# A third bank for the products behind the row maxima, and one bank for the products with v, in a fused attention and mixture-of-experts kernel

## Chip, cores and metric

The kernel runs on 1 core of a Trainium2 chip. The metric is the device time of one execution in microseconds (us), the median of the runs; lower is better.

## The reference

The input x has 8 batches of 256 tokens and 128 features. Cut to what matters:

```python
# attention: H = 16 heads of 8 features each
q, k, v = x @ Wq + bq, x @ Wk, x @ Wv
scores = einsum('bhqd,bhkd->bhqk', q, k) / sqrt(8) - slopes[h] * positions[k]
scores = where(causal, scores, -1e9)
out = einsum('bhqk,bhkd->bhqd', softmax(scores), v)
x1 = layernorm(x + out @ Wo + bo)
# feed forward: 2 rounds; each token picks 2 of 6 experts, and 2 shared experts always run
x = layernorm(x1 + ffn(x1))
```

Only the attention part is touched by the change.

## The kernel before

Every engine has its own instruction stream, written out by hand, and semaphores tie the streams together. After a start (loads, projections of q, k, v, maxima of batch 0) TensorE goes through eight calls of `batch(b, ...)` (lines 1386 to 1432), one for each batch; I call them loop 0 to loop 7. Then come eight steps of feed forward, two rounds for each of four groups of 512 tokens.

The softmax is done in two passes. In loop b, TensorE makes two kinds of scores:

- scores for the maxima of batch b + 1, twelve units k = 0 to 11, which I call M0 to M11 (`scores_for_max`, lines 1244 to 1266). Each writes a causal mask (L1263) and then one product of 512 columns (L1265) into a PSUM bank; VectorE reduces the bank to maxima (L866). M0, M3, M6 and M9 have a mask of 512 columns and the others one of 256. Two banks, 0 and 1, take turns, so a unit waits until VectorE is done with the unit two before it (L1255).
- scores for the exponentials of batch b, four units SE0 to SE3 (`scores_for_exp`, L1274 and L1278), which contain the maxima as extra rows, and so need all twelve maxima of batch b. ScalarE turns them into probabilities (L680, two instructions a unit, `exps`), GpSimd zeroes what lies above the diagonal (L552, two instructions a unit, `causal_select`), and TensorE multiplies with v, PV0 to PV3 (`product_with_v`, L1292 and L1296).

PV0 to PV3 write alternately to banks 5 and 6, and ScalarE copies each result to SBUF (L687, `copy_av`). A product with v waits for the copy of the product two before it (L1286).

At the end of a loop the maxima of the next batch are split in two by VectorE (`split_m`, L873 and L875), transposed by TensorE into the second half of bank 6 (`transpose_m`, L1307, here TM), copied by ScalarE (`copy_m`, L696) and put into the score operands by four DMAs on the SP queue (L365), before the next loop's SE0 can start.

The rest of a loop finishes the batch before: TensorE transposes its attention output (TO0 and TO1, L1318), VectorE normalises it (L881 and L885), TensorE transposes it back (TN, L1324) and projects it (L1330), VectorE adds the residual, takes moments (L892 to L906) and, a loop later, does the layer norm (L911). In loop 1 alone, GpSimd also adds the output bias to x, in four operations of a whole group (L564), one behind each unit's two selects. In loop 4 VectorE first does five small splits of router weights (L1032 to L1037), ahead of its first reduction.

The order on TensorE in a regular loop before is

```
M0 PV3(of b-1) M1 M2 TO0 SE0 M3 M4 SE1 M5 TO1 PV0 M6 M7 SE2 TN M8 M9 PV1 M10 project M11 SE3 TM PV2
```

VectorE takes the twelve reductions in order, with the normalising operations behind the fourth and the seventh, then the split, the residual and the moments. ScalarE's order in a regular loop is copy of PV3, exponentials of unit 0 and 1, copy of PV0, exponentials of unit 2, the copy of TN, copy of PV1, exponentials of unit 3, `copy_m`, copy of PV2.

Of the kernel before, what the change touches and what calls it, by code (L numbers as in the profile page):

```python
# [28 lines left out]
ALU = mybir.AluOpType  # L29
ACT = mybir.ActivationFunctionType  # L30
AX = mybir.AxisListType

P = 128
B, S, D = 8, 256, 128
H, HD = 16, 8
# [5 lines left out]
U = 4  # L41
HU = H // U
NBANK = 3 * U
NST = 3
ROWS_QK = 3 * HU * HD
ROWS_MAX = ROWS_QK + 2 * HU
# [17 lines left out]
def program(nc, x, Wq, bq, Wk, Wv, Wo, bo, router_W, router_b, gate_bias, exp_Wup, exp_bup, exp_Wg, exp_bg,  # L64
# [3 lines left out]
    with ctx:  # L68
# [6 lines left out]
        banks = ctx.enter_context(nc.psum_tensor("banks", [P, 8, 512], F32))  # L75
# [61 lines left out]
        v_st = [sba(f"v_st{p}", [P, TB, H, 32]) for p in range(2)]  # L137
# [3 lines left out]
        probs = [sba(f"probs{r}", [P, HU * S + HU * P]) for r in range(2)]  # L141
        o_t = [sba(f"o_t{p}", [P, U, S]) for p in range(2)]
# [85 lines left out]
        max_done = sem("max_done")  # L228
# [3 lines left out]
        mT_copied = sem("mT_copied")  # L232
# [8 lines left out]
        ot_copied = sem("ot_copied")  # L241
# [72 lines left out]
        def wait(eng, s, value):  # L314

            if not isinstance(value, int) or value > 0:
                eng.wait_ge(s, value)
# [14 lines left out]
                eng.sem_inc(s, 1)  # L332


        max_bank = [banks[:, 0, :], banks[:, 1, :]]
        exp_bank0 = banks[:, 2:4, :].rearrange("p a c -> p (a c)")
        exp_bank1 = banks[:, 4, :]
        av_bank = [banks[:, 5, 0:S], banks[:, 6, 0:S]]
        mT_bank = banks[0:2 * H, 6, S:2 * S]
        mT_first = banks[0:2 * H, 0, 0:S]  # L340
        misc = banks[:, 7, :]

# [4 lines left out]
        up_bank = [banks[:, 3, :], banks[:, 5, :]]  # L347
        down_bank = [banks[:, 6, :], banks[:, 7, :]]
        half_bank = [banks[:, 7, :], banks[:, 6, :]]

        def qkv_banks(g):

# [287 lines left out]
        def _(act):  # L640
# [41 lines left out]
            def copy_av(b, p, u):  # L682
                n = 4 * b + u
                wait_from_1(act, av_done, n + 1)
                if u == 0:
                    wait_from_1(act, oT_done, 2 * (b - 1))
                act.copy(o_t[p][:, u, :], av_bank[u % 2]).then_inc(ot_copied, 1)  # L687

            def copy_m(b):

# [111 lines left out]
            for half in range(2):  # L802
# [3 lines left out]
                for t in range(TB * half, TB * half + TB):  # L806
                    last = act.activation(squares[:, t, :], y_sum[1][:, t, :], ACT.Square, scale=float(D) ** -0.5, accum_out=ms[:, t:t + 1])
# [3 lines left out]
        def _(dve):  # L811
# [44 lines left out]
            def maxima(b, k):  # L856
                u, part = divmod(k, 3)
                dve.wait_ge(s_done, NBANK * b + k + 1)
                if k == 0:
                    wait(dve, m_lo, b)  # L860
                if part == 0:
                    dst, heads = m_neg[:, 0, HU * u:HU * u + HU], HU
                else:
                    h0 = HU * u + 2 * (part - 1)
                    dst, heads = m_neg[:, 1, h0:h0 + 2], 2
                dve.tensor_reduce(dst, max_bank[k % 2].rearrange("p (h k) -> p h k", h=heads), AX.X, ALU.max, negate=True).then_inc(max_done, 1)  # L866

            def split_m(b):
                dve.wait_ge(max_done, NBANK * (b + 1))
                wait(dve, mT_done, b)  # L870
# [110 lines left out]
            def batch(b, behind, last):  # L981


                for k in range(NBANK):
                    if not last:
# [181 lines left out]
            for half, tiles in enumerate(halves):  # L1167
                dve.wait_ge(half_scaled, half + 1)
                dve.wait_ge(half_rms, half + 1)
                for t in range(tiles.start, tiles.stop):  # L1170
                    last = dve.scalar_tensor_tensor(out=x_end[q][:, t, :], in0=y_end[q][:, t, :], scalar=rms_inv[:, t:t + 1], in1=x1[:, g * GT + t, :], op0=ALU.mult, op1=ALU.add)
                last.then_inc(half_xend, 1)
                dve.wait_ge(half_xend, half + 1)
                for t in range(tiles.start, tiles.stop):
                    last = dve.bn_stats(stats2[:, t, :], x_end[q][:, t, :])
                last.then_inc(half_bn, 1)
                dve.wait_ge(half_bn, half + 1)
                for t in range(tiles.start, tiles.stop):
                    last = dve.bn_aggr(mv2[:, t, :], stats2[:, t, :])
# [10 lines left out]
        def _(pe):  # L1190
# [53 lines left out]
            def scores_for_max(b, k):  # L1244


                p = b % NST
                u, part = divmod(k, 3)
                if k == 0:
                    pe.wait_ge(st_in[p], 16 * (1 + HU) * (b // NST + 1))  # L1250
                    if b < NST:
                        pe.wait_ge(const_in[p], 16 * HU)
                        pe.wait_ge(ones_set, p + 1)

                wait(pe, max_done, NBANK * b + k - 1)  # L1255
                if b == 1 and k == 0:
                    pe.wait_ge(mT_copied, 1)
                bank = max_bank[k % 2]
                if part == 0:
                    first, heads, width, q0 = HU * u, HU, P, 0  # L1260
                else:
                    first, heads, width, q0 = HU * u + 2 * (part - 1), 2, S, P
                pe.matmul(bank.rearrange("p (h k) -> p h k", h=heads)[:, :, width - P:width], ident_bf[:], causal_bf[:, 0:heads, :],  # L1263
                          start=True, stop=False, skip_group_check=True)
                pe.matmul(bank.rearrange("p (h k) -> p h k", h=heads), q_st[p][0:ROWS_MAX, u, q0:q0 + P], k_st[p][0:ROWS_MAX, first:first + heads, 0:width],  # L1265
                          start=False, stop=True, skip_group_check=True).then_inc(s_done, 1)
# [14 lines left out]
            def product_with_v(b, p, u):  # L1281
                n = 4 * b + u
                r = u % 2
                if u == 0:
                    pe.wait_ge(v_ready, b + 1)
                wait(pe, ot_copied, n - 1)  # L1286
                if u == 3:

                    pe.wait_ge(mT_copied, min(b + 2, B))
                pe.wait_ge(sel_done, 2 * n + 1)  # L1290
                for j in range(HU):
                    pe.matmul(av_bank[r][32 * j:32 * j + 32, :], v_st[p][:, 0, U * j + u, :], probs[r][:, S * j:S * j + S],  # L1292
                              start=True, stop=False, skip_group_check=True, tile_position=(0, 32 * j))
                pe.wait_ge(sel_done, 2 * n + 2)
                for j in range(HU):
                    last = pe.matmul(av_bank[r][32 * j:32 * j + 32, P:S], v_st[p][:, 1, U * j + u, :], probs[r][:, HU * S + P * j:HU * S + P * j + P],  # L1296
                                     start=False, stop=True, skip_group_check=True, tile_position=(0, 32 * j))
                last.then_inc(av_done, 1)

            def transpose_m(b):  # L1300
                pe.wait_ge(m_lo, b + 1)
                wait(pe, mT_copied, b)

                wait(pe, ot_copied, 4 * b - 2)
                bank = mT_bank if b else mT_first
                for t in range(TB):
                    last = pe.transpose(bank[:, P * t:P * t + P], m_split[:, t, :].bitcast(F32), ident[:])  # L1307
                last.then_inc(mT_done, 1)
# [77 lines left out]
            def batch(b, p, first, last):  # L1386


                def maxima(*ks):
                    if not last:  # L1390
                        for k in ks:
                            scores_for_max(b + 1, k)

                maxima(0)
                if last:
                    transposes(0)
                if not first:
                    product_with_v(b - 1, 1 - p, 3)
                maxima(1, 2)
                if not first:  # L1400
                    transpose_o(b - 1, 1 - p, 0)
                scores_for_exp(b, 0)
                if last:
                    keep_warm(WARM_LAST, ident_bf[:], 1)
                maxima(3, 4)
                scores_for_exp(b, 1)
                maxima(5)
                if last:
                    pe.wait_ge(rw_split, 5)
                    gates(0)  # L1410
                if not first:
                    transpose_o(b - 1, 1 - p, 1)
                product_with_v(b, p, 0)
                maxima(6, 7)
                scores_for_exp(b, 2)
                if last:
                    transposes(1)
                if not first:
                    transpose_norm(b - 1)
                maxima(8, 9)  # L1420
                product_with_v(b, p, 1)
                maxima(10)
                if not first:
                    project(b - 1)
                maxima(11)
                scores_for_exp(b, 3)
                if last:
                    weights_t(0)
                    gates(1)
                if not last:  # L1430
                    transpose_m(b + 1)
                product_with_v(b, p, 2)
# [6 lines left out]
            for half in range(2):  # L1439
                for n in range(4):  # L1440
                    last = pe.transpose(banks[:, 5 + half, P * n:P * n + P], up_w[:, 4 * half + n, :], ident[:])
                last.then_inc(upT_done, 1)
            pe.transpose(banks[:, 4, 0:2 * E + NS + 1], b_rows[:], ident[0:2 * E + NS + 1, 0:2 * E + NS + 1]).then_inc(bcol_done, 1)
            for half in range(2):
                pe.wait_ge(upT_copied, half + 1)
                for n in range(4):
                    e = 4 * half + n
                    last = pe.matmul(banks[:, 5 + half, P * n:P * n + P], up_t[:, e, :], gate_w[:, min(e, E), :])
                last.then_inc(wg_made, 1)
            pe.wait_ge(bcol_copied, 1)  # L1450
            for e in range(N):
                col = e if e < E else E + e
                last = pe.matmul(banks[:, 4, e:e + 1], gate_w[:, min(e, E), :], b_cols[:, col:col + 1])
# [140 lines left out]
```

## Time and profile before

| what | value |
|---|---|
| median of 3 runs | 325.22 us (325.21 to 327.62) |
| the profiled execution's own time | 325.52 us |
| its span in the trace | 323.5 us |
| TensorE busy | 300.2 us (93% of the span) |
| VectorE busy | 228.9 us (71%) |
| ScalarE busy | 146.9 us (45%) |
| GpSimd busy | 166.9 us (52%) |
| loops 0 to 7 in the trace | about 36 to 152 us |

In the profile PE is TensorE, PEld its weight load, DVE VectorE, ACT ScalarE, POOL GpSimd and SP the queue that issues most of the DMAs. The span lies 2.0 us below the execution's own time; that part is outside the trace.

### The profile page before, as it was taken

How to read it: one execution, taken by the hardware profiler on the slowest of the kernel's cores; microseconds unless marked ns; L12 is line 12 of the kernel's file. 1: busy time of each engine (PE TensorE's matmuls, PEld its weight loads, DVE VectorE, ACT ScalarE, POOL GpSimd, SP SyncE). 2: the span in 40 equal slices, each digit the busy share in tenths (PEclk: the TensorE clock that was granted, in tenths of full speed). 3: DMA queues.
4: the chain of work that ended last, by engine and by line, in shares of the span. 5: the costliest groups of instructions: out<-in, count | busy, mean ns of one | idle time of the engine just before them, and what ended most of it. 6: DMA issues, size and time to landing. Idle time of an engine off the chain costs nothing.

```text
span 323.5 us, 6341 instructions
## 1 busy us (share of the span) xinstructions
PE 300.2 (93%) x2232; PEld 238.5 (74%) x2248; DVE 228.9 (71%) x534; ACT 146.9 (45%) x297; POOL 166.9 (52%) x250
## 2 busy tenths in 40 slices
PE   7989899989989999999989999999999999999970
PEld 3867556666766676677778888989889888877760
DVE  3567865878796878759666486684966849657685
ACT  3633365545636456558433434535326353261410
POOL 4960165854536355474362573726646274586714
PEclk9999999999999999999999999999999999999995
DMA  6766685040313120000514050140502206042111
GB/s 185 232 203 214 195 328 167 3 136 28 105 23 98 42 63 5 2 5 5 195 43 155 2 176 22 46 151 2 197 2 98 98 5 196 0 132 99 34 32 32
DMA packets 27540, 30.38 MB, mean 94 GB/s; under 512 B 3026, under 2 KB 18998, under 8 KB 27510
## 3 DMA queue, kind: packets, MB, share of 16 engines
q1 hardware_dynamic: 27012, 29.75, 28.5%
q8 instruction: 18, 0.29, 0.4%
q10 hardware_dynamic: 498, 0.23, 0.3%
q14 instruction: 12, 0.10, 0.1%
HBM read 22.27 MB, written 7.50 MB: 92 GB/s over the span
## 4 chain that ended last, share of the span: by engine, by line
PE 65%; DVE 12%; issue 8%; SPq 5%; POOL 5%; ACT 2%; DMA 1%; POOLq 0%; DVEq 0%; ACTq 0%
PE banks L1335 20%; PE banks L1382 12%; PE banks L1265 7%; PE banks L1292 4%; PE banks L1263 4%; POOL silu_w L621 4%; PE banks L1274 3%; DVE m_neg L866 3%; PE banks L1278 2%; PE banks L1318 2%; PE banks L1296 2%; PE banks L1368 1%; PE banks L1324 1%; DVE hid_w L1062 1%; PE banks L1236 1%
## 5 line engine op out<-in xcount | busy, mean ns | idle before, releaser
L1335 PE MATMUL banks<-f_hi,up_gate 128*128 128x512 f32 x256 | 97.4, 418 | 2.0 <-DVE hid_w L1062 1.1
L866 DVE TENSOR_REDUCE m_neg<-banks 128x2 f32<-128x512 f32 (+1 forms) x96 | 64.5, 687 | 25.6 <-PE banks L1265 24.7
L621 POOL TENSOR_TENSOR silu_w<-silu,wb_sb 128x512 f32<-128x512 f32 x48 | 62.4, 1315 | 20.7 <-ACT silu L775 15.7
L680 ACT ACTIVATE probs<-banks 128x1024 f32<-128x1024 f32 x64 | 48.4, 808 | 34.1 <-PE banks L1274 34.1
L775 ACT ACTIVATE silu<-banks,gate_b 128x512 f32<-128x512 f32 x64 | 43.5, 684 | 44.5 <-PE banks L1335 32.2
L1062 DVE SCALAR_TENSOR_TENSOR hid_w<-banks,b_cols,silu_w 128x512 f32<-128x512 f32 x48 | 35.8, 747 | 36.7 <-POOL silu_w L621 34.6
L1335 PEld LDWEIGHTS banks<-f_hi,up_gate 128*128 128x128 f32 x256 | 48.3, 189 | 13.2 <-DVE hid_w L1062 3.9
L1382 PEld LDWEIGHTS banks<-down_w,hid_w 128*128 128x128 f32 x384 | 50.1, 191 | 3.9
L1382 PE MATMUL banks<-down_w,hid_w 128*128 128x128 f32 x384 | 50.5, 275 | 0.0
L1335 PE MATMUL banks<-f_lo,up_gate 128*128 128x512 f32 x128 | 50.1, 392 | 0.0
L550 POOL TENSOR_TENSOR step<-step 1x1 f32<-1x1 f32 x64 | 11.7, 183 | 67.6 <-ACT probs L680 67.6
L1265 PE MATMUL banks<-k_st,q_st 104*128 104x512 f32 x96 | 45.8, 514 | 0.0
L552 POOL TENSOR_SCALAR_AFFINE_SELECT probs<-probs 128x512 f32<-128x512 f32 x64 | 40.0, 625 | 0.0
L611 POOL TENSOR_TENSOR hid_sum<-hid_s 128x512 f32<-128x512 f32 x7 | 9.1, 1295 | 44.9 <-DVE hid_s L1062 44.9
L1263 PE MATMUL banks<-causal_bf,ident_bf 128*128 128x256 bf16 (+1 forms) x83 | 25.5, 307 | 1.9 <-DVE m_neg L866 1.8
L1335 PEld LDWEIGHTS banks<-f_lo,up_gate 128*128 128x128 f32 x128 | 24.4, 190 | 2.3
L1274 PE MATMUL banks<-q_st,k_st 112*128 112x256 f32 x128 | 21.8, 293 | 0.1
L1263 PEld LDWEIGHTS banks<-causal_bf,ident_bf 128*128 128x128 bf16 x96 | 9.3, 97 | 16.8 <-issue 9.4
L1274 PEld LDWEIGHTS banks<-q_st,k_st 112*128 112x128 f32 x128 | 18.4, 190 | 3.5 <-issue 2.7
L1292 PE MATMUL banks<-probs,v_st 128*32 128x256 f32 x256 | 20.4, 391 | 0.0
L687 ACT COPY o_t<-banks 128x256 f32<-128x256 f32 x32 | 12.0, 374 | 18.2 <-PE banks L1296 18.1
L1265 PEld LDWEIGHTS banks<-k_st,q_st 104*128 104x128 f32 x96 | 19.2, 200 | 0.1
(177 smaller groups left out, 477.6 us busy)
## 6 DMA issues: line engine op xcount, KB each, us to landing
wb_sb<-w_rows SPq DMA_DIRECT2D x48, 256.0 KB, 4.4
q_st<-qk_rows SPq DMA_DIRECT2D x8, 384.0 KB
k_st<-qk_rows SPq DMA_DIRECT2D x32, 96.0 KB
x_sb<-in_L_attn_x_dram SPq DMA_DIRECT2D x4, 256.0 KB, 4.1
qk_rows<-qk_parts SPq DMA_DIRECT2D x2, 512.0 KB, 3.1
qk_rows<-qk_parts SPq DMA_DIRECT2D x1, 1024.0 KB, 4.5
qk_rows<-xb_sb SPq DMA_DIRECT2D x1, 1024.0 KB, 4.8
qk_rows<-x SPq DMA_DIRECT2D x1, 1024.0 KB, 5.2
```

The source lines that it names most:

```text
L552: pool.affine_select(out=v, in_=v, compare_op=ALU.is_ge, fill=0.0, base=0, pattern=[[0, HU], [1, P]], channel_multiplier=-1).then_inc(sel_ ...
L621: pool.tensor_tensor(silu_w[e % 2][:], silu[e % 2][:], wb_sb[s % 2][:, e, :], ALU.mult).then_inc(silu_w_done, 1)
L680: act.activation(probs[r][:, lo:lo + w], bank, ACT.Exp).then_inc(exp_done, 1)
L775: act.activation(silu[u % 2][:], gate_bank[u % 2], ACT.Silu, bias=gate_b[:, e:e + 1]).then_inc(silu_done, 1)
L866: dve.tensor_reduce(dst, max_bank[k % 2].rearrange("p (h k) -> p h k", h=heads), AX.X, ALU.max, negate=True).then_inc(max_done, 1)
L1062: dve.scalar_tensor_tensor(out=dst[:], in0=up_bank[u % 2], scalar=up_b, in1=factor[:], op0=ALU.add, op1=ALU.mult).then_inc(hid_done, 1)
L1263: pe.matmul(bank.rearrange("p (h k) -> p h k", h=heads)[:, :, width - P:width], ident_bf[:], causal_bf[:, 0:heads, :], start=True, stop=Fa ...
L1265: pe.matmul(bank.rearrange("p (h k) -> p h k", h=heads), q_st[p][0:ROWS_MAX, u, q0:q0 + P], k_st[p][0:ROWS_MAX, first:first + heads, 0:width],
L1274: last = pe.matmul(exp_bank0[:, S * j:S * j + S], k_st[p][0:ROWS_EXP, HU * u + j, 0:P], q_st[p][0:ROWS_EXP, u, :])
L1292: pe.matmul(av_bank[r][32 * j:32 * j + 32, :], v_st[p][:, 0, U * j + u, :], probs[r][:, S * j:S * j + S], start=True, stop=False, skip_gro ...
L1335: last = pe.matmul(bank, w, f[s % NF][:], start=(k == 0), stop=(k == 2))
L1382: last = pe.matmul(bank[:, P * t:P * t + P], tile[:, P * t:P * t + P], w, start=(first and opens), stop=last_one, skip_group_check=True)
```

## The change

- The scores for the maxima go through three banks, 0, 1 and 6, so a unit waits until VectorE is done with the unit three before it. Batch 0, and the first two units of batch 1, still use two banks.
- All products with v go to bank 5 (in the last loop they still alternate), so a product with v waits for the copy of the product just before it.
- The transposed maxima move from the second half to the first half of bank 6. A unit that uses bank 6 is so behind the copy of the transposed maxima, which gives M2 of each loop from the second on a wait; PV3 loses its wait for the same copy.
- The scores for the maxima stand one slot sooner in TensorE's order.

The order after is

```
M0 M1 PV3(of b-1) M2 M3 TO0 SE0 M4 M5 SE1 M6 TO1 PV0 M7 M8 SE2 TN M9 M10 PV1 M11 project SE3 TM PV2
```

No instruction of any engine is added or removed but for waits.

```diff
-        max_bank = [banks[:, 0, :], banks[:, 1, :]]
+        max_bank = [banks[:, 0, :], banks[:, 1, :], banks[:, 6, :]]
...
-        mT_bank = banks[0:2 * H, 6, S:2 * S]
+        mT_bank = banks[0:2 * H, 6, 0:S]
...
+        def bank_of_max(b, k):
+
+            return max_bank[k % 2 if b == 0 else k % NMAX]
+
+        def bank_of_av(b, u):
+
+            return av_bank[u % 2 if b == B - 1 else 0]
...
-                wait(pe, max_done, NBANK * b + k - 1)
-                if b == 1 and k == 0:
-                    pe.wait_ge(mT_copied, 1)
-                bank = max_bank[k % 2]
+                ring = 2 if b == 0 or b == 1 and k < 2 else NMAX
+                wait(pe, max_done, NBANK * b + k + 1 - ring)
+                if b == 1 and k == 0 or b > 1 and k == 2:
+                    pe.wait_ge(mT_copied, b)
+                bank = bank_of_max(b, k)
...
-                wait(pe, ot_copied, n - 1)
-                if u == 3:
-
-                    pe.wait_ge(mT_copied, min(b + 2, B))
+                if b == B - 1 and u:
+                    pe.wait_ge(ot_copied, n - 1)
+                    if u == 1:
+                        pe.wait_ge(mT_copied, B)
+                else:
+                    wait(pe, ot_copied, n)
...
             def transpose_m(b):
                 pe.wait_ge(m_lo, b + 1)
                 wait(pe, mT_copied, b)
-
-                wait(pe, ot_copied, 4 * b - 2)
...
-                maxima(0)
+                maxima(0, 1)
...
-                maxima(1, 2)
+                maxima(2, 3)
...
-                maxima(3, 4)
+                maxima(4, 5)
                 scores_for_exp(b, 1)
-                maxima(5)
+                maxima(6)
...
-                maxima(6, 7)
+                maxima(7, 8)
...
-                maxima(8, 9)
+                maxima(9, 10)
                 product_with_v(b, p, 1)
-                maxima(10)
+                maxima(11)
                 if not first:
                     project(b - 1)
-                maxima(11)
                 scores_for_exp(b, 3)
```

## Rows read from the trace of the kernel before

**Rows 1.** The page's head: span and number of instructions.

```profile
span 323.5 us, 6341 instructions
```

**Rows 2.** Waits in loops 1 to 6: who for whom, total us, times, longest.

```profile
PEld banks L1307 <- DVE m_split L875: 3.7, 7, 0.7
...
PEld banks L1324 <- DVE o_norm L885: 1.1, 6, 0.2
```

**Rows 3.** Timeline of TensorE, loops 4 to 5: start, us, work, idle before and releaser.

```profile
105.71 0.64 PE L1274 MATMUL banks<-q_st,k_st 112*128 112x256 f32 x4
...
108.75 0.64 PE L1292 MATMUL banks<-probs,v_st 128*32 128x256 f32 x8
...
110.62 0.71 PE L1274 MATMUL banks<-q_st,k_st 112*128 112x256 f32 x4
...
111.57 0.39 PE L1263 MATMUL banks<-causal_bf,ident_bf 128*128 128x512 bf16 x1
...
112.04 0.28 PE L1263 MATMUL banks<-causal_bf,ident_bf 128*128 128x256 bf16 x1
...
112.54 0.71 PE L1274 MATMUL banks<-q_st,k_st 112*128 112x256 f32 x4
...
119.38 0.61 PE L1330 MATMUL banks<-wo,o_norm_t 128*128 128x128 f32 x4
...
119.83 0.27 PE L1263 MATMUL banks<-causal_bf,ident_bf 128*128 128x256 bf16 x1
...
120.17 0.64 PE L1274 MATMUL banks<-q_st,k_st 112*128 112x256 f32 x4
...
121.56 0.39 PE L1307 MATMUL banks<-ident,m_split 128*32 128x128 f32 x2 [0.35 <-DVE m_split L875]
```

**Rows 4.** Timeline of VectorE at the end of loop 5: the split of the maxima.

```profile
121.10 0.18 DVE L873 CAST m_split<-m_neg 128x32 fp32r<-128x32 f32 x1
```

**Rows 5.** Timeline of ScalarE around the end of loop 4, and of GpSimd there.

```profile
106.39 1.51 ACT L680 ACTIVATE probs<-banks 128x1024 f32<-128x1024 f32 x2 [1.32 <-PE banks L1274]
107.78 0.35 ACT L696 CAST m_rows<-banks 32x256 fp32r<-32x256 f32 x1
108.34 0.37 ACT L687 COPY o_t<-banks 128x256 f32<-128x256 f32 x1 [0.21 <-PE banks L1296]
...
111.37 1.51 ACT L680 ACTIVATE probs<-banks 128x1024 f32<-128x1024 f32 x2 [1.32 <-PE banks L1274]
...
108.37 0.62 POOL L552 TENSOR_SCALAR_AFFINE_SELECT probs<-probs 128x512 f32<-128x512 f32 x1
```

**Rows 6.** Timeline around the end of loop 1, GpSimd, VectorE and TensorE.

```profile
60.23 1.28 POOL L564 TENSOR_TENSOR xb_sb<-x_sb,bo_all 128x512 f32<-128x512 f32 x1
...
61.59 0.18 DVE L873 CAST m_split<-m_neg 128x32 fp32r<-128x32 f32 x1
...
63.24 1.98 DVE L906 TENSOR_SCALAR var<-mv 128x2 f32<-128x2 f32 x1
...
63.92 1.27 POOL L564 TENSOR_TENSOR xb_sb<-x_sb,bo_all 128x512 f32<-128x512 f32 x1
...
65.87 0.28 PE L1263 MATMUL banks<-causal_bf,ident_bf 128*128 128x256 bf16 x1 [0.85 <-DVE m_neg L866]
```

**Rows 7.** Timeline in loop 7: a VectorE operation of two SBUF inputs and a select.

```profile
147.31 0.71 DVE L963 TENSOR_TENSOR sel_g<-half_sel,g_val 128x24 f32<-128x24 f32 x1
...
147.35 0.62 POOL L552 TENSOR_SCALAR_AFFINE_SELECT probs<-probs 128x512 f32<-128x512 f32 x1
```

**Rows 8.** Timeline of TensorE in loops 0, 4 and 7.

```profile
45.77 0.64 PE L1274 MATMUL banks<-q_st,k_st 112*128 112x256 f32 x4
...
47.40 0.39 PE L1307 MATMUL banks<-ident,m_split 128*32 128x128 f32 x2 [0.59 <-DVE m_split L875]
...
95.45 0.28 PE L1263 MATMUL banks<-causal_bf,ident_bf 128*128 128x256 bf16 x1 [0.48 <-DVE m_neg L866]
...
139.08 0.66 PE L1318 MATMUL banks<-ident,o_t 128*128 128x128 f32 x4 [0.49 <-ACT o_t L687]
```

More of the change, by code:

```diff
@@ L43 @@
 NBANK = 3 * U
+NMAX = 3
 NST = 3
@@ L686, in copy_av @@
                     wait_from_1(act, oT_done, 2 * (b - 1))
-                act.copy(o_t[p][:, u, :], av_bank[u % 2]).then_inc(ot_copied, 1)
+                act.copy(o_t[p][:, u, :], bank_of_av(b, u)).then_inc(ot_copied, 1)
             def copy_m(b):
@@ L865, in maxima @@
                     dst, heads = m_neg[:, 1, h0:h0 + 2], 2
-                dve.tensor_reduce(dst, max_bank[k % 2].rearrange("p (h k) -> p h k", h=heads), AX.X, ALU.max, negate=True).then_inc(max_done, 1)
+                dve.tensor_reduce(dst, bank_of_max(b, k).rearrange("p (h k) -> p h k", h=heads), AX.X, ALU.max, negate=True).then_inc(max_done, 1)
             def split_m(b):
@@ L1285, in product_with_v @@
                     pe.wait_ge(v_ready, b + 1)
-                wait(pe, ot_copied, n - 1)
-                if u == 3:
-                    pe.wait_ge(mT_copied, min(b + 2, B))
+                if b == B - 1 and u:
[4 more added lines that the diff above has]
+                    wait(pe, ot_copied, n)
                 pe.wait_ge(sel_done, 2 * n + 1)
                 for j in range(HU):
-                    pe.matmul(av_bank[r][32 * j:32 * j + 32, :], v_st[p][:, 0, U * j + u, :], probs[r][:, S * j:S * j + S],
+                    pe.matmul(bank_of_av(b, u)[32 * j:32 * j + 32, :], v_st[p][:, 0, U * j + u, :], probs[r][:, S * j:S * j + S],
                               start=True, stop=False, skip_group_check=True, tile_position=(0, 32 * j))
@@ L1295, in product_with_v @@
                 for j in range(HU):
-                    last = pe.matmul(av_bank[r][32 * j:32 * j + 32, P:S], v_st[p][:, 1, U * j + u, :], probs[r][:, HU * S + P * j:HU * S + P * j + P],
+                    last = pe.matmul(bank_of_av(b, u)[32 * j:32 * j + 32, P:S], v_st[p][:, 1, U * j + u, :], probs[r][:, HU * S + P * j:HU * S + P * j + P],
                                      start=False, stop=True, skip_group_check=True, tile_position=(0, 32 * j))
```

## The prediction

> **What bounds the kernel now.** I read the page's head first, for the span of 323.5 us [rows 1], then the waits of loops 1 to 6, then the timelines of single loops. TensorE is busy nearly all the time, and what it does per loop isn't changed, so only its waits can be won. The list of waits shows two that come back in every loop: the transpose of the maxima waits for VectorE's split, and TN waits for the normalised output [rows 2]. The timeline gives the loop its measure. I cut it at two marks, the first matmul of SE3 and that of SE0. From SE3 of loop 4 at 105.71 to SE0 of loop 5 at 110.62 are 4.91 us, from there to SE3 at 120.17 are 9.55 us, so a regular loop takes 14.46 us [rows 3]. TM starts 1.39 us behind SE3 [rows 3], and the row says that it waited.
>
> **Unit prices.** A score unit with the long mask takes 0.47 us of TensorE (111.57 to 112.04), one with the short mask 0.34 us (119.83 to 120.17), the projection 0.45 us (119.38 to 119.83) [rows 3].
>
> **The part from SE0 to SE3.** Before, it holds M3 to M11, after, M4 to M11. Between SE0 and SE1 stand two units in both. That step takes 1.92 us (110.62 to 112.54) [rows 3] and is set by ScalarE: the exponentials that must free SE1's bank start at 111.37 [rows 5], and M4 with 0.34 us would have let SE1 go at 112.38. With M4 and M5 instead of M3 and M4, TensorE is ready 0.13 us sooner, and waits 0.13 us longer: this cheaper unit brings nothing. Behind SE1, seven units become six: 0.34 us less. TN's wait goes too: M6 is now in front of TO1 and PV0, so its reduction is no longer between TO1 and the second normalisation, which then ends well over a microsecond before TN. That is 1.1 us over six loops [rows 2], 0.18 us each. Together 0.52 us, so 9.03 us.
>
> **The part from SE3 to SE0.** TM can't start before M11's reduction and the split. M11 starts at 119.83, the split at 121.10, TM at 121.56 [rows 3, 4]: 1.73 us from M11 to TM. After, the projection stands between M11 and SE3, so SE3 starts 0.34 + 0.45 = 0.79 us behind M11 instead of 0.34, and TM 0.94 us behind SE3 instead of 1.39. That wins 0.45 us. But M3, 0.47 us, now stands in this part. Net 0.02 us longer, and a regular loop takes about 13.96 us, 0.50 us less.
>
> **What the third bank does.** It lets two units be issued ahead of PV3 and M2 and M3 behind it without waiting for VectorE. M3 waits for M0's reduction, as M2 did, and comes 0.37 us later in order. It costs no engine time.
>
> **What the single bank costs.** Only PV3 can feel it. PV0, PV1 and PV2 stand whole microseconds behind the copy they now wait for. PV2's copy by ScalarE is queued behind the exponentials of unit 3 and the copy of the maxima: they start at 106.39, 107.78 and 108.34 [rows 5], in the same distances from SE3, since SE3 sets them. PV2 ends earlier after, so its copy starts as soon as the maxima's copy allows: about 107.78 + 0.35 = 108.13, 2.42 us behind SE3, or 0.1 sooner, as copies overlap. It ends some 2.75 us behind SE3, and 0.15 us for the semaphore (as an exponential's end to SE1) makes 2.9. PV3 started 3.04 us behind SE3 (108.75) [rows 3]; after, it stands 0.45 us less for TM and 0.34 us more for M1, so 2.93 us. Cost nothing, with a margin near zero. Its second half needs the select that ends at 108.99 [rows 5], 3.28 us behind SE3, and would start about 3.4. Bounds: from nothing (the copy hides) to 0.37 us a loop (the whole copy of 0.37 us shows); I take nothing, as the rows put the copy just ahead.
>
> **The moved wait for the transposed maxima.** It was in front of PV3 and is in front of M2, further back; the copy starts 2.07 us behind SE3 and M2 comes at 3.7: nothing. Queued behind M2 would be SE0 and all of the loop. The DMAs for the maxima's rows go out behind that same copy, which ScalarE's exponentials of unit 3 set and not TM, so an earlier TM doesn't hasten them; and SE0 keeps its distance from SE3 (4.93 against 4.91), so it isn't late for them either.
>
> **The loops that aren't regular.** Loop 0 has no projection and no TN. M3 waits for VectorE where M2 did, and M5's 0.34 us behind SE1 go; SE3, at 45.77 before, comes some 0.25 us sooner, and TM, 1.63 us behind it at 47.40 [rows 8], some 0.5 us sooner. M3 eats nearly all of that again, so I take 0.15 us at loop 1's SE0 (bounds 0 and 0.3).
>
> At the end of loop 1 two of VectorE's operations meet GpSimd. L906 takes 1.98 us, exactly as long as GpSimd's select and the bias operation at 63.92, and ends with it at 65.2; M2 then waits until 65.87 [rows 6]. In loop 7 a VectorE operation of two SBUF inputs takes 0.71 us beside a select of 0.62 us, and ends with it [rows 7]. So VectorE operations of such kinds wait for GpSimd's. The Trainium skill's page "SBUF — State Buffer", section "Who interferes with whom", says that such a pair of ports is taken for a whole instruction and the other engine blocks fully; by that rule the split (two SBUF inputs) would also wait for the bias operation at 60.23, and the rows neither show nor deny this, as the split came just behind it.
>
> The bias operation at 60.23 ends at 61.51, and the split starts at 61.59 [rows 6]. GpSimd runs without a gap from loop 1's SE0 on, so after the change this end moves by only 0.15 us, to 61.36, while the split would be ready at about 60.5. If it is held, TM of loop 1 starts near 61.6. That is hidden: L906 and the last bias operation move with SE3, by 0.15 + 0.52 = 0.67 us, so M3 waits until 65.87 - 0.67 = 65.20 in any case, and TM plus 3.2 us is less. M3 is 0.13 us dearer than M2, so this part loses 0.13 us.
>
> At the end of loop 3 VectorE has five small splits more, and M2 waits until 95.45 [rows 8]. After, L906 comes while the first select runs and can end between the two selects, but the splits behind it must still pass the second; I take 0.18 us won there and 0.13 lost for the dearer unit, 0.05 us.
>
> In loop 7 nothing but the first transpose is in question: TO0 at 139.08 waits for PV3's copy [rows 8]. PV3's second half was 3.49 us behind SE3 and is 3.4 then: with the transposes of x1 in front of it I take 0.15 us won. Beyond that, the feed forward follows the same chain, later work being ordered by TensorE and VectorE, and no cover is gone there.
>
> **The sum.** 0.15 (loop 0) + 6 x 0.52 (loops 1 to 6, from SE0 to SE3) = 3.27; less 3 x 0.02 for the regular parts from SE3 to SE0, less 0.13, plus 0.05, plus 0.15 gives 3.28 us. The span of 323.5 us [rows 1] becomes 320.2, the execution's own 325.52 us becomes 322.2; the median lies 0.3 us lower, at 325.22 us, and becomes 321.9 us.
>
> **The rivals.**
> - GpSimd doesn't stand in the way. If L906 slips in front of the last bias operation of loop 1, and the split isn't held either, M3's wait goes and TM plus 3.2 us decides: TM near 60.9, M3 at 64.1 instead of 65.2, 1.1 us more. Time 320.8 us. For it: L906 starts sooner relative to the selects. Against it: the row of 1.98 us [rows 6]. Chance 0.12.
> - Part of it is given back at PV3. If ScalarE's copy of PV2 ends 0.25 us later than I reckon, PV3 waits in each of seven loops, 1.75 us. Time 323.6 us. For it: my margin is 0.03 us. Against it: rows 5 leave ScalarE nothing else in front of that copy. Chance 0.24.
> - Slower: the single bank makes a round from TensorE to ScalarE and back the thing that sets the loop. PV3 would wait for the copy, TO0 for PV3's copy, SE0 for TO0. The kernel loses from the point where this is later than 0.47 us a loop (3.28 over seven). With a copy 0.6 us late it is 7 x 0.6 - 3.28 = 0.9 us slower, 326.1 us; above 0.95 us late it is beyond 1%. For it, the queue of ScalarE; against it, its idle time of 0.21 us in front of that very copy [rows 5]. Chance 0.07.
> - It doesn't do what it says: VectorE's reductions at the loop's end aren't earlier, TM still waits 0.4 us, and only TN and a unit's slot are won. Six times 0.45 us less of the gain leaves 0.6 us, 324.6 us. Chance 0.05; rows 3 and 4 show the split right behind M11 and nothing else.
>
> **How the numbers follow.** The forecast, 321.9 us, has 0.52, with its own range from 321.3 to 322.7 us (bounds of loop 0, of loops 1 and 3, and 0.1 us a loop at PV3). The range for 8 in 10 reaches to 320.6 us for the first rival and to 323.9 us for the second. One per cent, 3.25 us, is about what a measurement of this kernel can tell from no change, and the forecast lies just at it: a little over half of its chance and all of the first rival's give faster 0.42; slower by over 1% keeps 0.03 of the third rival's chance and a little for what I haven't seen, 0.05; within 1% is 0.53.
>
> **What would show it.** Right: a regular loop of 13.96 us, TM 0.94 us behind SE3, no wait of TN for o_norm, SE1 still 1.92 us behind SE0, PV3 without an idle row for o_t. Wrong: a wait of L1292 for ScalarE's copy in every loop; M units waiting for the transposed maxima; SE0 waiting for a DMA; a regular loop still near 14.4 us.

## The result and the profile after

The changed kernel takes 322.63 us (median of 6 runs, 321.32 to 323.13), the kernel before 325.71 us in the same set of runs. The ratio is 0.9889, with a 95% interval of 0.9854 to 0.9925: 1.1% faster, 3.1 us by the medians. I forecast 321.9 us from 325.22, 3.3 us less. The profiled execution has a span of 320.0 us where before had 323.5 [rows 1].

The first view is the page's head and TensorE's line.

```profile
span 320.0 us, 6364 instructions
...
PE 299.3 (94%) x2248; PEld 237.7 (74%) x2248; DVE 227.8 (71%) x534; ACT 146.5 (46%) x297; POOL 167.1 (52%) x250
```

TensorE does the same work, and the span is 3.5 us shorter. Its waits in loops 1 to 6, with TM of loop 0, say which idle time went (who for whom, total us, times, longest).

```profile
PEld banks L1317 <- DVE m_split L884: 1.3, 2, 0.9
PEld banks L1304 <- ACT o_t L696: 1.3, 5, 0.3
...
PEld banks L1308 <- POOL probs L561: 0.9, 4, 0.2
```

The wait of TM for the split was there in every loop, 3.7 us over 7 [rows 2]; the list has it in two loops only, loops 0 and 1. The wait of TN for the normalised output [rows 2] isn't in the list any more. The list still names PV3's weight loads, first half for ScalarE's copy and second half for GpSimd's select, 0.2 to 0.3 us each; what they cost is answered under "The single bank" below.

The timeline of TensorE in loops 4 to 5 answers to rows 3: SE3, TM, PV3, SE0, SE1, M11, projection, SE3, TM.

```profile
103.24 0.72 PE L1284 MATMUL banks<-q_st,k_st 112*128 112x256 f32 x4
...
104.26 0.40 PE L1317 MATMUL banks<-ident,m_split 128*32 128x128 f32 x2
...
106.29 0.64 PE L1304 MATMUL banks<-probs,v_st 128*32 128x256 f32 x8
...
108.26 0.72 PE L1284 MATMUL banks<-q_st,k_st 112*128 112x256 f32 x4
...
109.22 0.29 PE L1273 MATMUL banks<-causal_bf,ident_bf 128*128 128x256 bf16 x1
...
110.19 0.71 PE L1284 MATMUL banks<-q_st,k_st 112*128 112x256 f32 x4
...
116.45 0.28 PE L1273 MATMUL banks<-causal_bf,ident_bf 128*128 128x256 bf16 x1
...
116.81 0.61 PE L1340 MATMUL banks<-wo,o_norm_t 128*128 128x128 f32 x4
117.18 0.72 PE L1284 MATMUL banks<-q_st,k_st 112*128 112x256 f32 x4
...
118.20 0.39 PE L1317 MATMUL banks<-ident,m_split 128*32 128x128 f32 x2
```

SE3 to SE0 takes 5.02 us (103.24 to 108.26), SE0 to SE3 8.92 us (108.26 to 117.18): a regular loop of 13.94 us instead of 14.46. TM carries no wait in its row and starts 1.02 us behind SE3. Yet VectorE still sets it. This is the second half of the split in loop 5:

```profile
117.96 0.19 DVE L884 TENSOR_TENSOR m_split<-m_neg,m_split 128x32 fp32r<-128x32 f32 x1
```

It ends at 118.15, and TM starts at 118.20. TM stands these 0.05 to 0.06 us behind the split in every loop of all ten traces, whether its row has a wait or not. From M11 to TM it is 1.75 us (116.45 to 118.20), where rows 3 have 1.73: the chain over VectorE is as long as before, but the projection, which stood in front of it, now lies inside it. By M4, which follows SE0 by 0.96 us (108.26 to 109.22), I estimate that TensorE itself could have started TM only some 0.06 us sooner.

ScalarE at the end of loop 4, the queue in front of PV2's copy, answers to rows 5.

```profile
104.00 1.51 ACT L689 ACTIVATE probs<-banks 128x1024 f32<-128x1024 f32 x2 [0.98 <-PE banks L1284]
105.40 0.35 ACT L705 CAST m_rows<-banks 32x256 fp32r<-32x256 f32 x1
105.65 0.36 ACT L696 COPY o_t<-banks 128x256 f32<-128x256 f32 x1
```

PV2's copy ends at 106.01, 2.77 us behind SE3 (I had 2.75), and PV3 starts at 106.29, 0.28 us later. From M1, the unit before it, to PV3 it is 0.45 us, as from M10 to PV1 (115.21 to 115.66), where no copy is near.

The end of loop 1 answers to rows 6: VectorE's split and variance, GpSimd's bias operations, TM and M3.

```profile
59.97 1.27 POOL L573 TENSOR_TENSOR xb_sb<-x_sb,bo_all 128x512 f32<-128x512 f32 x1
...
60.28 0.99 DVE L882 CAST m_split<-m_neg 128x32 fp32r<-128x32 f32 x1
...
61.55 0.39 PE L1317 MATMUL banks<-ident,m_split 128*32 128x128 f32 x2 [0.72 <-DVE m_split L884]
...
62.74 1.62 DVE L915 TENSOR_SCALAR var<-mv 128x2 f32<-128x2 f32 x1
...
63.06 1.27 POOL L573 TENSOR_TENSOR xb_sb<-x_sb,bo_all 128x512 f32<-128x512 f32 x1
...
65.01 0.39 PE L1273 MATMUL banks<-causal_bf,ident_bf 128*128 128x512 bf16 x1
```

The split's first operation, 0.18 us before [rows 6], takes 0.99 us: it starts inside the bias operation and ends 0.03 us behind it, at 61.27. The prediction had this as a possibility, and held that it would be hidden behind L906's counterpart, which is L915 here. What it had in view was the split's operation with two inputs in SBUF; what is held here is its first operation, a cast with one, and the other one takes its 0.19 us behind it.

The trace after starts its loops 0.28 us earlier (TM of batch 0 at 33.04, before at 33.32), which isn't of the change. So stretches are compared from here on, not times of the clock.

The table holds, for each kernel, the stretches read from TensorE's timeline, in us. "Loop" is a regular one, SE0 to SE0. "1 to 2" and "3 to 4" are the parts from SE3 to SE0 at those ends, which aren't regular. "All" is from SE0 of loop 0 to SE0 of loop 7.

| kernel | SE0 to SE3 | SE3 to SE0 | loop | TM behind SE3 | 1 to 2 | 3 to 4 | all |
|---|---|---|---|---|---|---|---|
| before | 9.55 | 4.91 | 14.46 | 1.39 | 5.92 | 5.54 | 101.88 |
| the change | 8.91 | 5.02 | 13.94 | 1.02 | 6.11 | 5.68 | 98.47 |
| e1, M11 back behind projection | 9.08 | 5.39 | 14.46 | 1.39 | 6.03 | 5.64 | 100.58 |
| e2, new order, old banks | 8.91 | 5.02 | 13.93 | 1.02 | 6.69 | 6.26 | 99.45 |
| e3, new banks, old order | 9.55 | 4.93 | 14.49 | 1.39 | 4.93 | 4.93 | 100.41 |
| e4, before with M11 forward | 9.50 | 4.86 | 14.36 | 1.26 | 4.86 | 5.55 | 100.34 |
| e5, M6 in front of SE1 | 8.62 | 5.02 | 13.65 | 1.02 | 6.17 | 5.67 | 96.81 |
| e6, bias operations spread | 8.91 | 5.02 | 13.93 | 1.02 | 5.01 | 5.68 | 97.49 |
| e7, both | 8.62 | 5.02 | 13.65 | 1.02 | 5.04 | 5.68 | 95.59 |
| e8, and the router's splits moved | 8.62 | 5.02 | 13.64 | 1.02 | 5.04 | 5.03 | 95.32 |

### The profile page after: what moved, and what is told of

Same layout as the page of the kernel before. It is cut to its first block, busy times and chain, and to the rows that moved or that the text cites. A ratio compares the mean times of both kernels' runs of the same rounds, so it can differ in the third digit from the quotient of the medians.

```text
span 320.0 us, 6364 instructions
## 1 busy us (share of the span) xinstructions
PE 299.3 (94%) x2248; PEld 237.7 (74%) x2248; DVE 227.8 (71%) x534; ACT 146.5 (46%) x297; POOL 167.1 (52%) x250
## 4 chain that ended last, share of the span: by engine, by line
PE 68%; DVE 11%; issue 7%; SPq 5%; POOL 5%; ACT 2%; DMA 1%; POOLq 0%; DVEq 0%; ACTq 0%
PE banks L1345 20%; PE banks L1392 12%; PE banks L1275 6%; PE banks L1273 5%; PE banks L1284 5%; PE banks L1304 4%; POOL silu_w L630 4%; PE banks L1288 3%; PE banks L1328 2%; PE banks L1308 2%; DVE m_neg L875 2%; PE banks L1378 1%; DVE hid_w L1071 1%; PE banks L1245 1%; PE banks L1385 1%
## 5 line engine op out<-in xcount | busy, mean ns | idle before, releaser
L875 DVE TENSOR_REDUCE m_neg<-banks 128x2 f32<-128x512 f32 (+1 forms) x96 | 62.5, 686 | 22.9 <-PE banks L1275 22.3
L1275 PE MATMUL banks<-k_st,q_st 104*128 104x512 f32 x96 | 45.1, 514 | 0.0
L1273 PE MATMUL banks<-causal_bf,ident_bf 128*128 128x256 bf16 (+1 forms) x96 | 30.6, 318 | 1.2 <-DMA k_st<-qk_rows 0.5
```

The lines of the kernel that those rows point to most:

```text
L875: dve.tensor_reduce(dst, bank_of_max(b, k).rearrange("p (h k) -> p h k", h=heads), AX.X, ALU.max, negate=True).then_inc(max_done, 1)
```

## The experiments

The first four share their runs of the kernel before (median 325.49 us), the last four theirs (325.76 us). The intervals of e1 to e4 lie above that of the change and overlap each other, those of e7 and e8 lie below it, and those of e5 and e6 overlap it. So the times alone don't tell e5 or e6 from the change, nor e8 from e7; there the stretches in the table decide.

### e1: M11 behind the projection again

```diff
-                maxima(11)
                 if not first:
                     project(b - 1)
+                maxima(11)
                 scores_for_exp(b, 3)
```

> The change with one unit put back: M11 stands behind the projection again, all else as changed. My theory (the projection over M11's reduction and the split is the largest single term): TM starts 1.4 us behind SE3 instead of 1.02, in each of loops 1 to 6, so 6 x 0.37 = 2.2 us more than the change, about 324.8 us where before has 325.7, and a wait for m_split of 0.35 us in each loop. Rival (the third bank and the slots of M2 to M10 carry the gain): within 0.5 us of the change, 322.6 to 323.1 us.

Measured: 324.34 us, ratio to before 0.9959 (0.9941 to 0.9976). One unit put back takes 2.11 of the 3.41 us away that the change wins in "all", and a regular loop is back at 14.46 us. TensorE at the end of loop 5: projection, M11, SE3, TM.

```profile
118.27 0.71 PE L1340 MATMUL banks<-wo,o_norm_t 128*128 128x128 f32 x4
118.82 0.27 PE L1273 MATMUL banks<-causal_bf,ident_bf 128*128 128x256 bf16 x1
...
119.16 0.64 PE L1284 MATMUL banks<-q_st,k_st 112*128 112x256 f32 x4
...
120.54 0.39 PE L1317 MATMUL banks<-ident,m_split 128*32 128x128 f32 x2 [0.35 <-DVE m_split L884]
```

TM is 1.72 us behind M11 as in rows 3 and 4, and it waits. Measured at SE3, that is 0.37 us of the 0.53 and the part from SE0 to SE3 the other 0.16. Measured from PV1 it is one term: the projection's 0.55 us (118.27 to 118.82) stand in front of M11 again and not inside M11's chain. In front of the same unit the projection took 0.45 us before [rows 3]; right behind PV1 it takes 0.10 us more. The other moves thus net nothing in a regular loop: TN's wait is gone (TN comes 0.40 us behind SE2's second half, before 0.61), but SE1 waits 0.11 us longer (it comes 0.61 us behind the unit in front of it, before 0.50), and the projection costs 0.10 us more. The expected 324.8 of 325.7 us is a ratio of 0.9972, inside the interval near its edge. The rival falls.

### e2: the new order on the old banks

```diff
-                maxima(0)
+                maxima(0, 1)
...
-                maxima(1, 2)
+                maxima(2, 3)
```

and so on for all units as in the change, with two banks for the maxima and two for the products with v.

> The new order alone: maxima on two banks, products with v on two banks, the transposed maxima where they were. My theory: a regular loop still takes 13.9 us, as M3 and M5 find their reductions done; only where VectorE starts late (loops 0, 2 and 4) M3 must wait for M1's reduction and not M0's, 0.6 us each, 1.8 us in all: 324.4 us where before has 325.7. Rival (the third bank is needed in every loop): a regular loop of 14.2 us or more and no gain over before.

Measured: 323.95 us, ratio 0.9949 (0.9934 to 0.9964). The regular loop is that of the change, 13.93 us. So the third bank brings nothing there. It brings 0.58 us at each of the two ends where VectorE is late (6.69 against 6.11, 6.26 against 5.68). There two units wait, here M2 and M3 at the end of loop 1.

```profile
66.81 0.28 PE L1263 MATMUL banks<-causal_bf,ident_bf 128*128 128x256 bf16 x1 [0.59 <-DVE m_neg L866]
...
67.41 0.39 PE L1263 MATMUL banks<-causal_bf,ident_bf 128*128 128x512 bf16 x1
```

M3 comes 0.60 us behind M2, where 0.34 would do. The 0.6 us that I expected of loop 0 isn't there.

### e3: the new banks in the old order

The change's banks and waits, and the order of the kernel before.

> The three banks, the single bank for products with v and the moved transposed maxima, with the old order. My theory: a regular loop stays at 14.46 us or gets 0.1 us longer, since PV3 has one unit less between it and PV2's copy; loops 0, 2 and 4, where M2 waited for M0's reduction, win 0.5, 0.9 and 0.6 us. In all 1.4 to 2.0 us less than before, 323.9 us where before has 325.7. Rival (the single bank costs its whole copy in each loop): PV3 waits 0.37 us in seven loops, no gain or slower, 325.7 to 326.5 us.

Measured: 323.92 us, ratio 0.9944 (0.9927 to 0.9962). The regular loop is 14.49 us, 0.03 more than before: this is what the single bank costs, with even one unit less as cover than in the change. TN waits for the normalised output again, 0.18 us in each loop, so it was the order that took this wait away. ScalarE's copy of PV2 and PV3 on TensorE, end of loop 5:

```profile
120.97 0.38 ACT L696 COPY o_t<-banks 128x256 f32<-128x256 f32 x1 [0.21 <-PE banks L1308]
```
```profile
121.40 0.64 PE L1304 MATMUL banks<-probs,v_st 128*32 128x256 f32 x8
```

The copy ends at 121.35 and PV3 starts 0.05 us later. Both irregular ends fall to 4.93 us: in the old order the third bank takes away the whole wait for M0's reduction, since M2 no longer needs it and M3 stands behind SE0. In the new order M3 is in front of SE0 and still waits.

### e4: one unit moved in the kernel before

```diff
-                maxima(10)
+                maxima(10, 11)
                 if not first:
                     project(b - 1)
-                maxima(11)
```

> The kernel before with one unit moved: M11 in front of the projection. By the price that I gave TM's wait alone, 0.45 us in each of loops 1 to 6, 2.7 us less than before, 323.0 us where before has 325.7. My theory of the cover: with no M1 and M3 between, PV3's second half meets the select that ends 3.3 us behind SE3, and SE0 the DMA of the transposed maxima, which ScalarE's exponentials set and not TM, so SE0 stays 4.8 to 4.9 us behind SE3 instead of 4.91: 0 to 0.7 us less than before, 325.0 to 325.7 us.

Measured: 324.07 us, ratio 0.9962 (0.9945 to 0.998), so 1.2 us less. Neither forecast was right. A regular loop wins 0.10 us, not 0.45 and not nothing. VectorE at the end of loop 5 says why.

```profile
119.26 1.29 DVE L866 TENSOR_REDUCE m_neg<-banks 128x2 f32<-128x512 f32 x2 [0.42 <-PE banks L1265]
120.58 0.18 DVE L873 CAST m_split<-m_neg 128x32 fp32r<-128x32 f32 x1
```

M10 and M11 are issued back to back, and their reductions take 1.29 us back to back, while the units take 0.34 us. M11's reduction now waits for M10's, not for M11. TM comes 1.26 us behind SE3, 0.13 us sooner, and 0.08 us of this is lost again before SE0. The second theory had most of that right: PV3's second half now meets the select.

```profile
123.21 0.16 PEld L1296 LDWEIGHTS banks<-probs,v_st 128*32 128x32 f32 x8 [0.34 <-POOL probs L552]
```

It starts 3.42 us behind SE3 (119.79), where 3.4 was the estimate. SE0 doesn't meet the DMA: no wait for it is in the list. Of the whole 1.54 us (101.88 to 100.34), 1.06 us stand at the end of loop 1 alone: with TM earlier, L906 runs in front of GpSimd's operations. In loop 2, 0.18 us of it are lost again, as M4 waits for VectorE in front of SE1.

```profile
63.92 0.21 DVE L906 TENSOR_SCALAR var<-mv 128x2 f32<-128x2 f32 x1
```

It took 1.98 us before [rows 6]. This is the part of the first rival's mechanism that concerns L906, seen in another kernel.

### e5: M6 in front of SE1

```diff
-                maxima(4, 5)
+                maxima(4, 5, 6)
                 scores_for_exp(b, 1)
-                maxima(6)
```

> The change with M6 moved in front of SE1. In the change SE1 starts 1.92 us behind SE0 in every loop, whatever two units stand between, as it waits for the exponential, which leaves TensorE idle for 0.24 us. My theory (that wait is real idle time and another unit fills it): SE1 starts 2.1 to 2.2 us behind SE0, the part from SE0 to SE3 takes 8.67 us instead of 8.91, 7 x 0.24 = 1.7 us less than the change, 321.0 us where before has 325.7. Rival (a later SE1 delays its exponentials and selects, and PV1 waits for them): the part stays at 8.9 us, no difference from the change.

Measured: 320.49 us, ratio 0.9847 (0.9824 to 0.987). SE0, M4, M5, M6 and SE1 on TensorE:

```profile
108.45 0.72 PE L1284 MATMUL banks<-q_st,k_st 112*128 112x256 f32 x4
...
109.41 0.29 PE L1273 MATMUL banks<-causal_bf,ident_bf 128*128 128x256 bf16 x1
...
109.77 0.28 PE L1273 MATMUL banks<-causal_bf,ident_bf 128*128 128x256 bf16 x1
...
110.13 0.39 PE L1273 MATMUL banks<-causal_bf,ident_bf 128*128 128x512 bf16 x1
...
110.60 0.65 PE L1284 MATMUL banks<-q_st,k_st 112*128 112x256 f32 x4
```

SE1 starts 2.15 us behind SE0, right behind M6, and the part to SE3 takes 8.62 us: 0.29 us a loop won. The wait for the exponential was real idle time; the change had left it there, and made it longer by a cheaper unit.

### e6, e7, e8: GpSimd's bias operations and the router's splits out of VectorE's way

```diff
-                    if b == 1:
-                        x_with_bias(u)
+                    if u == 0 and 1 <= b <= NG:
+                        x_with_bias(b - 1)
```

> The change with GpSimd's four bias operations spread over loops 1 to 4, one behind the first unit's selects of each, instead of all in loop 1. My theory (VectorE's split and L906's counterpart wait for the bias operations at the end of loop 1, as the price of the first rival had it): the split's first operation takes 0.18 us there and not 0.99, TM starts 1.02 us behind SE3 and not 1.83, SE0 of loop 2 5.0 us behind SE3 and not 6.11; 1.1 us less than the change, 321.6 us where before has 325.7. Rival (what makes these operations long is something of VectorE's own, such as its instruction stream): they stay long, no difference.

> Both: M6 in front of SE1 and the bias operations spread. If the two are independent, as I hold, 1.7 + 1.1 = 2.8 us less than the change, 319.9 us where before has 325.7. If one waits where the other was hidden, less than 2.2 us.

> As the run before, and VectorE's five splits of router weights moved from the start of loop 4 to behind its eighth reduction, where VectorE waits for TensorE. My theory: SE0 of loop 4 comes 5.0 us behind SE3 and not 5.68, 0.65 us less, 319.2 us where before has 325.7, so the third bank then never makes a difference. Rival: the splits delay the later reductions instead, TM of loop 4 waits as long, no difference.

Measured: e6 321.21 us, ratio 0.9875 (0.9849 to 0.99); e7 319.53 us, ratio 0.9809 (0.9794 to 0.9824); e8 318.99 us, ratio 0.9792 (0.9778 to 0.9807). The end of loop 1 in e6, split and variance on VectorE:

```profile
60.28 0.18 DVE L882 CAST m_split<-m_neg 128x32 fp32r<-128x32 f32 x1
...
61.93 0.45 DVE L915 TENSOR_SCALAR var<-mv 128x2 f32<-128x2 f32 x1
```

The split starts at 60.28 as in the change and takes 0.18 us and not 0.99; the part from SE3 to SE0 falls from 6.11 to 5.01 us. The 1.1 us are what I had priced for the first rival. So the bias operations made these instructions long, not anything of VectorE's own. Against the change, "all" falls by 0.98 us in e6, by 1.66 in e5 and by 2.88 in e7, 0.24 more than the two together. Of this, 0.06 us are the end of loop 1, where in e5 the blocked split held TM 2.11 us behind SE3 and not 1.83. The other 0.18 us lie in loop 0, which takes 13.39 us in the change, 13.38 in e5, 13.50 in e6 and 13.32 in e7; its end waits for a DMA, and the cause of these differences stays open.

In e8 the five splits stand behind the eighth reduction of loop 4. The part 3 to 4 falls from 5.68 to 5.03 us as expected, but four reductions in a row follow them, and TM of loop 4 waits. TM's row:

```profile
101.71 0.39 PE L1321 MATMUL banks<-ident,m_split 128*32 128x128 f32 x2 [0.21 <-DVE m_split L884]
```

It comes 1.33 us behind SE3 and not 1.02, so about half of it is given back: 0.27 us of 0.65 remain in "all". The rival had this right in part.

## Why the prediction held, and where its steps were off

**The bound.** That only TensorE's waits could be won holds: its work is the same (299.3 us busy, before 300.2), and the stretch from TM of batch 0 to TO0 of loop 7 is 105.76 us before and 102.43 us after (33.04 to 135.47), 3.33 us less where the sum had 3.28. Behind it, the two traces take 184.4 and 184.5 us, so nothing was lost or won in the feed forward.

**Regular loops.** 13.96 us foretold, 13.94 measured. The halves are less exact: 8.91 against 9.03, and 5.02 against 4.93. SE3 follows the projection by 0.37 us (116.81 to 117.18), not by the 0.45 that I read from the projection to a score unit, so it stands 0.73 us behind M11 and not 0.79. TM, which comes 1.75 us behind M11 as foretold (1.73), is then 1.02 us behind SE3 and not 0.94. The mark had moved, not TM. Of the 0.12 us between 9.03 and 8.91, 0.06 are this mark and 0.03 are TN, whose wait was worth 0.21 us and not the 0.18 of the list; the last 0.03 I can't place.

**TM's wait.** Its shortening is the largest term, by e1, and the mechanism is the foretold one: M11 to TM stays as long, with the projection inside. But I wrote it down to the projection alone. e4 shows that this is half of the reason: with M10 directly in front of it, M11's reduction queues behind M10's and only 0.13 us are won. In the change PV1 stands between M10 and M11, and M11's reduction is 0.69 us with nothing in front of it, so the slot by which all units moved is needed too. My price of 0.45 us a loop was right for the two moves together (0.45 for the projection less the 0.02 by which M11 to TM is longer) and wrong for the one.

**The third bank.** I had it hide VectorE's lateness in M3's place; e2 shows that it is worth 1.0 us in "all", 0.58 us at each of two places less 0.17 us in loop 0, and e3 that in the old order it would have been worth more at these places (5.92 to 4.93, 5.54 to 4.93) and nothing else.

**The single bank.** Foretold at nothing with almost no margin; measured at nothing in the change, and at 0.03 us a loop in e3. One sign that I had named against me is there all the same: PV3's weight load has an idle time before it that is put down to the copy, 0.25 us in five loops. It isn't the single bank's, as e2 has the same with two banks, where PV3 doesn't wait for this copy.

```profile
109.27 0.16 PEld L1292 LDWEIGHTS banks<-probs,v_st 128*32 128x32 f32 x8 [0.25 <-ACT o_t L687]
```

The kernel before had 0.34 us at this place. The matmul of PV3 itself has no idle time. The rivals that rested on the single bank, partly given back and slower, are refuted.

**SE1.** That it stays 1.92 us behind SE0 whatever stands between held in the change, and e5 turns the same wait into a gain.

**End of loop 1.** TM near 61.6 was foretold; 61.55 is measured, which with the 0.28 us of the start is 61.83. M3 was to come at 65.20; 65.01 is measured, or 65.29. TM is 0.23 us late mainly because GpSimd's operation wasn't 0.15 us sooner, as SE0 of loop 1 wasn't either. That TM's delay was hidden holds: M3 waits for the reductions that follow L915, which ends at 64.36. The blocked split was argued from rows of other instructions and from the page "SBUF — State Buffer" of the Trainium skill, section "Who interferes with whom". By its rule the port pair is held for a whole instruction; the trace after agrees with 0.99 us for 0.18 us of work, and e6 shows the cause. The prediction gave as the reason that the split has two SBUF inputs. The operation that was held has one, so the effect was named, and the reason given for it was not quite the right one.

**End of loop 3.** This step failed, by a small sum. I had VectorE 0.18 us earlier and the part 0.05 us shorter; it is 0.14 us longer (5.68 against 5.54). The variance did end with the first select, but the first of the router's splits then took the whole second one. VectorE and GpSimd in the change:

```profile
91.22 0.84 DVE L1041 CAST rout_parts<-rout_w 128x12 fp32r<-128x12 f32 x1
```
```profile
91.40 0.63 POOL L561 TENSOR_SCALAR_AFFINE_SELECT probs<-probs 128x512 f32<-128x512 f32 x1
```
```profile
93.51 0.39 PE L1273 MATMUL banks<-causal_bf,ident_bf 128*128 128x512 bf16 x1 [0.51 <-DVE m_neg L875]
```

The split ended at 92.06, the select at 92.03, and M3 came 4.86 us behind SE3 (88.65), where M2 had come 4.84 us behind it (95.45 [rows 8] less 90.61).

**Loops 0 and 7.** At loop 1's SE0 I took 0.15 us; TM came 0.50 us earlier as foretold, but SE0, at 50.80, is 17.76 us behind TM of batch 0, before 51.08 - 33.32 = 17.76: nothing. The trace has it waiting for the transposed maxima's DMA, 0.17 us, and the trace before had this wait too, 0.15 us, which the prediction left out for loop 0: an earlier TM can't help a score unit that waits for a DMA. In loop 7 0.09 us were won (TO0 4.35 us behind SE3, before 4.44), not 0.15. The weight load in front of loop 1's SE0, in the change and then in the kernel before:

```profile
50.80 0.19 PEld L1284 LDWEIGHTS banks<-q_st,k_st 112*128 112x128 f32 x1 [0.17 <-DMA q_st<-m_rows]
```
```profile
51.08 0.54 PEld L1274 LDWEIGHTS banks<-q_st,k_st 112*128 112x128 f32 x4 [0.15 <-DMA q_st<-m_rows]
```

These misses, 0.19, 0.15 and 0.06 us, with 0.06 us at the end of loop 1 and 0.09 us in each of the three regular parts from SE3 to SE0, are made up by the six parts from SE0 to SE3, each 0.12 us shorter than foretold. Half of that is the moved mark. The rest has nothing to do with the misses in loops 0, 1, 3 and 7, so that the sum came out within 0.05 us is in part luck.

## What to carry to other kernels

Where one engine is full and the others aren't, price an order by its waits alone: find the chain behind the last unit of a kind (here reduction, split, transpose), and put other work over it; but count what is queued on the helper engine in front of that last unit too. A further buffer is worth only the places where the consumer is late, and if these have a cause (here four operations on another engine, five small ones on its own), removing it can be worth more than the buffer (1.10 against 0.58 us at the end of loop 1). A wait that is no longer in the list can still set the time: compare when the work starts with when its releaser ends. A gate that doesn't move with the work in front of it is idle time to fill, and shows as a distance that stays the same.

## What the runs showed of the hardware

- A VectorE cast of 32 elements a partition took 0.99 us beside a GpSimd operation that was running, and 0.18 us without it (the change and e6). A cast of 12 elements took 0.84 us beside a select. Each ended 0.03 us after GpSimd's operation. Between two selects that stand 0.11 us apart, a waiting VectorE operation does get its turn: in the change the variance at the end of loop 3 ended at 91.31, 0.02 us behind the first select, and the next operation was stuck until the second ended.
- The same projection took 0.71 us directly behind a product with v (e1) and 0.61 us behind a score unit (before and the change). With a score unit next in both, that unit came 0.55 us behind its start in e1 and 0.45 us in the kernel before: 0.10 us for what stands in front of it.
- A transpose on TensorE that needs VectorE's split started 0.05 to 0.06 us behind its end in every loop of all ten traces.
